# Weight loads of a seven-stage attention kernel issued by GpSimd instead of SP

**Profiler page.** One profiled execution on the slowest core, in us unless ns is written; L12 is line 12 of the kernel. 1 busy time (PEld: TensorE's weight loads), 2 busy tenths in 40 slices (PEclk: granted clock), 3 DMA queues, 4 the chain that ended last, 5 costly groups with the idle time before them and its releaser, 6 DMA issues.

```text
span 720.7 us, 11640 instructions; the slowest of 8 cores (693.3 to 720.7 us)
## 1 busy us (share of the span) xinstructions
PE 602.0 (84%) x4224; PEld 487.0 (68%) x4224; DVE 437.7 (61%) x825; ACT 302.1 (42%) x771; POOL 271.8 (38%) x151
## 2 busy tenths in 40 slices
PE   0939999885889989899999999887846677868997
PEld 0726667784569979767777776557834567746985
DVE  5727776545765563456647767454569445695575
ACT  1129997225623211544435445432235411583421
POOL 6603000350047775734335543110335116102585
PEclk9969999995898877788889999898968788897999
DMA  6694210499006546992693766200695056811241
GB/s 184 145 199 111 39 53 1 109 229 238 26 1 193 173 146 181 261 261 74 162 260 97 205 168 165 99 2 0 163 271 165 1 137 176 232 56 59 85 159 50
DMA packets 47321, 96.08 MB, mean 133 GB/s; under 512 B 5280, under 2 KB 26400, under 8 KB 47264
## 3 DMA queue, kind: packets, MB, share of 16 engines
q1 hardware_dynamic: 47264, 95.34, 48.3%
HBM read 78.02 MB, written 17.30 MB: 132 GB/s over the span
## 4 chain that ended last, share of the span: by engine, by line
PE 56%; DVE 16%; DMA 11%; issue 7%; SPq 4%; ACT 4%; POOL 0%; ACTq 0%; DVEq 0%; POOLq 0%
PE in L381 8%; PE in L383 7%; PE in L382 7%; PE turn L1260 6%; PE mix L1295 6%; DMA q_stack<-scratch_q_l 6%; PE score L1246 5%; DMA scratch_q_l<-chunk_parts 3%; PE score L1234 3%; DVE probs L993 2%; DVE probs L996 2%; SPq L643 2%; PE score L1116 2%; PE in L1295 2%; PE score L381 2%
## 5 line engine op out<-in xcount | busy, mean ns | idle before, releaser
L742 POOL TENSOR_TENSOR w_low<-w_raw,w_high 128x1024 fp32r<-128x1024 f32 (+1 forms) x88 | 208.5, 2375 | 132.2 <-DVE w_high L895 128.0
L739 POOL TENSOR_SCALAR w_high<-w_raw 128x1024 fp32r<-128x1024 f32 (+1 forms) x50 | 51.5, 1031 | 279.6 <-PE in L383 150.3
L805 ACT ACTIVATE probs<-score,neg_max 128x512 f32<-128x512 f32 x128 | 89.0, 696 | 65.0 <-DVE neg_max L984 63.9
L1260 PE MATMUL turn<-ident,probs 128*128 128x128 f32 x560 | 96.2, 300 | 11.9 <-ACT probs L805 11.6
L984 DVE TENSOR_REDUCE neg_max<-score 128x1 f32<-128x512 f32 x128 | 84.7, 683 | 21.6 <-PE score L1234 14.2
L1260 PEld LDWEIGHTS turn<-ident,probs 128*128 128x128 f32 x560 | 75.4, 154 | 30.0 <-ACT probs L805 16.9
L815 ACT ACTIVATE turned<-turn 128x512 f32<-128x512 f32 x105 | 62.5, 596 | 42.9 <-PE turn L1260 42.6
L805 ACT ACTIVATE probs<-probs,neg_max 128x256 f32<-128x256 f32 x96 | 48.0, 501 | 49.6 <-DVE neg_max L996 49.5
L1295 PE MATMUL mix<-turned,v 128*32 128x128 f32 (+2 forms) x608 | 60.1, 368 | 2.2 <-DVE mixed L1027 2.2
L1246 PE MATMUL score<-k_stack,q_stack 128*128 128x512 f32 x128 | 49.2, 473 | 8.1 <-DMA q_stack<-scratch_q_l 8.1
L946 DVE CAST chunk_parts<-chunk 128x512 fp32r<-128x512 f32 x32 | 18.9, 589 | 57.9 <-ACT chunk L785 27.1
(11 more groups left out here) (148 smaller groups left out, 1442.9 us busy)
## 6 DMA issues: line engine op xcount, KB each, us to landing
w_raw<-in_weights SPq DMA_DIRECT2D x82, 512.0 KB, 6.4
k_stack<-scratch_k_l SPq DMA_DIRECT2D x16, 512.0 KB, 7.7
scratch_k_l<-chunk_parts SPq DMA_DIRECT2D x10, 512.0 KB, 3.7
scratch_q_l<-chunk_parts SPq DMA_DIRECT2D x10, 512.0 KB, 6.4
k_stack<-scratch_k_l SPq DMA_DIRECT2D x32, 128.0 KB, 5.1
q_stack<-scratch_q_l SPq DMA_DIRECT2D x16, 256.0 KB, 6.9
q_stack<-scratch_q_l SPq DMA_DIRECT2D x24, 128.0 KB, 4.8
k_stack<-scratch_k_l3s SPq DMA_DIRECT2D x16, 128.0 KB, 6.2
```

The lines of the kernel that those rows point to most:

```text
L742: nc.gpsimd.tensor_tensor(low, src, raw(high), ALU.subtract).then_inc(w_ready, 1)
L805: ins = nc.scalar.activation(probs[:, u % PROB_SLOTS, e * st.keys:(e + 1) * st.keys], src[:, e * st.keys:(e + 1) * st.keys], ACT.Exp, scal ...
L1260: ins = nc.tensor.transpose(turn_bank(st, i)[:, a:a + P], probs[:, u % PROB_SLOTS, b:b + P], ident[:, :])
```

**Starting point.**

| what | value |
|---|---|
| time, median of 3 runs | 716.44 us (715.83 to 718.32) |
| profiled execution, its own time | 722.44 us |
| span of its slowest core (core 1); all cores | 720.7 us; 693.3 to 720.7 us |
| mean granted TensorE clock, core 1; all cores | 0.882; 0.880 to 0.922 |
| busy: TensorE, VectorE, ScalarE, GpSimd | 602.0, 437.7, 302.1, 271.8 us |
| chain that ended last: TensorE, VectorE, DMA, SP's queue | 56%, 16%, 11%, 4% |
| weight loads: number of 512 KB, median to landing | 82, 6.4 us |
| M1 runs at about, M3 at about | 213 to 262 us, 668 to 721 us |

**Task.**

```python
# L0: 16 channels a head, over 512 positions; no norm
q, k, v = Wq @ x, Wk @ ctx, Wv @ ctx
x = Wo @ attention(q, k, v) + bo[:, None] + x
# L1: 32 channels a head, layer norm first; M1: the MLP behind it
h = attention(ln(x) @ q_w + q_b, ctx.T @ k_w + k_b, ctx.T @ v_w + v_b) @ cproj_w + cproj_b + x
x = h + gelu(ln(h) @ fc_w + fc_b) @ proj_w + proj_b        # 512 -> 2048 -> 512
# L2: 64 channels a head; q, k, v each the sum of a projection of x and one of ctx; norm behind it
...
# L3S: masked self-attention, 32 channels a head; L3C: the same over ctx; M3: a second MLP
...
```

**Modification.** The weight loads move from SP's block to GpSimd's. GpSimd issues the first four at its start, ahead of its memsets, and each later one behind the last split of the load that held its raw slot, once that split's semaphore has counted. The stacks' stores and loads, the context, x, constants, masks and the result stay on SP.

```diff
@@ SP's block
-                last_piece = {ld: n for n, ld, _, _ in PIECES.values()}
-                def load(ld):
-                    if ld >= RAW_LOADS:
-                        sp.wait_ge(w_ready, last_piece[ld - RAW_LOADS] + 1)
-                    sp.dma_start(w_raw[:, ld % RAW_LOADS, 0:LOADS[ld]], t["weights"][ld, :, 0:LOADS[ld]]
-                                 ).then_inc(w_loaded[ld % RAW_LOADS], 16)
-                load(0)
...
                     if kind == "load":
-                        if i:
-                            load(i)
                         continue
@@ GpSimd's block
+                def load(ld):
+                    nc.gpsimd.dma_start(w_raw[:, ld % RAW_LOADS, 0:LOADS[ld]], t["weights"][ld, :, 0:LOADS[ld]]
+                                        ).then_inc(w_loaded[ld % RAW_LOADS], 16)
+                for ld in range(RAW_LOADS):
+                    load(ld)
                 nc.gpsimd.memset(eps_col[:, :], EPS).then_inc(setup, 1)
...
+                last_piece = {ld: n for n, ld, _, _ in PIECES.values()}
...
                     nc.gpsimd.tensor_tensor(low, src, raw(high), ALU.subtract).then_inc(w_ready, 1)
+                    nxt = ld + RAW_LOADS
+                    if last_piece[ld] == n and nxt < len(LOADS):
+                        pool.wait_ge(w_ready, n + 1)
+                        load(nxt)
```

**Estimate beforehand.** The prediction took the path to be mostly TensorE's matmuls and the softmax, with almost nothing waiting for weights as such. It summed 716.4 + 5 (MLP issues) + 1 (start) - 3 (attention starts) = 719.4 us, range 707 to 733.

**After the run.** Change in run time: +3.4%.

The changed kernel took 742.15 us (median of four runs, 740.15 to 752.63) against 716.43 us: 1.0345 times the time before, 95% interval 1.0314 to 1.0376. Ratios, and the single times given of an experiment, are of executions that ran undisturbed; a median beside one may contain disturbed ones. The forecast was 719.4 us in a range of 707 to 733.

The account below looks back on a forecast made before the run.

Parts of the forecast that it names:

- the waits that the change removes: GpSimd's 129.3 us of waiting for weight loads and SP's 118.3 us before occupied slots, claimed largely off the path.
- GpSimd's issues in the MLPs: About 21 loads in two MLPs, 9 to 21 us of issuing, more than half absorbed; 5 us added to the path.
- The start: At kernel start, four weight loads contend with the context and x from the first microsecond; 1 us added.
- The gain of 3 us at the attention starts: Over five attention starts, weight loads no longer sit ahead of the stacks on SP; 3 us taken back.
- The way to 708 us: Opposite case: stacks overtake weights at attention starts, issues fit GpSimd's idle time, some 8 us off; over 0.3% faster: 0.35.

**Why the prediction was wrong.**

The forecast was 3 us slower; the kernel became 25.7 us slower (742.15 against 716.43).

**What bounds the kernel.** The prediction said that almost nothing waits for weights and that the waits that the change removes are largely off the path. That held: GpSimd's wait for weight loads fell from 129.3 to 5.1 us and the kernel got no faster for it. (TensorE's wait for a split in the last MLP, called the only one, was one of two, 0.8 and 0.7 us.)

**The step that failed** is the one behind it: waits off the path were taken as costing and giving nothing. The late raw loads had kept part of GpSimd's splits away from the moment in which VectorE forms the parts (high and low) of the q and k chunks. With the loads early, a split starts when TensorE releases its slot, which is when the projection of a chunk ends and VectorE's work on it begins. VectorE's subtraction does not run beside GpSimd's: it took about 2.75 us next to one and 0.69 us alone, and 18 of the program's 32 such subtractions were long instead of 10. This is the main cause, some 12 to 15 of the 25 us. With the splits in L2 and L3S held until VectorE had formed the parts, and nothing else added, the kernel fell to 726.9 us (1.013 times the time before, against 1.0345). That is 15 us, of which some 3.6 (by one execution of each) are no loss of the change: the wait left 4 long subtractions, fewer than the 10 of the kernel before. With only the loads' issues moved away from the parts the subtractions stayed long and the kernel stayed at 737.9 us. The loads' traffic may add to the loss: of 24 us by which L2's chunks reach their stacks later, 20 lie in forming the parts and some 4 in the transfers. With nearly all weight traffic taken out the changed kernel took 719.7 and 721.4 us with the long subtractions still there; what the kernel before would gain by that was not run, so the traffic's share of the 25 us stays open. The prediction had no term for the collision, although the kernel before showed the price: a subtraction of 2.76 us beside a split, directly before one of 0.69 us without.

**GpSimd's issues in the MLPs** were put at 5 us. The mechanism was right, the size too small: with those loads on SP the kernel came back by 8 us, to 734.0 us, and a pair of splits in the last MLP from 7.29 to 6.22 us. An issue of 0.57 to 0.98 us together with 0.30 us of waiting for the split before it took more than the 0.7 us idle per pair. The count was low too: GpSimd issued 25 loads in the two MLPs, not about 21.

**The start** was put at 1 us. The first scores came 7 us later. With four loads issued at once the key mask landed 4 us later; with those loads put back on SP the mask was early again, but the q stack took 15.1 us to land instead of 11.3 and only 2.4 us came off, uncertain by more than that.

**The gain of 3 us at the attention starts** did not come: L2's and L3S's first scores came 4 us later each. L1's attention did get 6 us shorter, and the stretch from L3S's first scores to those of L3C 5 us; with all three edits undone together the first went back and half of the second, and what made them was not traced.

**The way to 708 us**, issues fitting into GpSimd's idle time and stacks overtaking the weights, fails on both halves: in the last MLP no idle time was left, and in L2 the stores of the k and q chunks landed after 5.3 and 6.0 us at the median instead of 3.1 and 5.3.

All three undone at once (splits held, MLP loads and first four loads on SP) gave 716.3 us, 1.000 times the time before, with 54 loads still on GpSimd. This does not show that GpSimd's queue is free: L0's and L2's first scores still came 3.6 and 3.2 us later than before, made up for by attention stages that the held splits made shorter than before. What the kernel before would gain from holding its splits was not run.

**What to carry to other kernels.**

Before taking away a wait of an engine that is off the path, look at what it will do in the time set free, and at which other engine's rows get longer beside it: one row of 2.76 us next to the same row at 0.69 us is the warning. An early load is worth nothing if its consumer then runs against the critical engine; here holding the consumer brought 15 us, moving the load some 3, within the uncertainty. Issues on a computing engine cost time as soon as they exceed its idle time: here a pair of splits went from 6.22 to 7.29 us.

**What the runs showed of the hardware.**

VectorE's subtraction of two SBUF operands waits out a subtraction of GpSimd that began before it: 0.69 us became 2.73 to 2.77 us, to 0.55 us after the end of GpSimd's 2.42 to 2.46 us. VectorE's reduction of scores from PSUM did not suffer: 683 ns on average over 128 before and 682 after, and the 49 that ran wholly inside a subtraction of GpSimd (changed kernel, all cores) took 684. The Trainium skill, page "SBUF — State Buffer", section "Who interferes with whom", says that a VectorE instruction with two SBUF inputs contends with a GpSimd instruction that reads SBUF, and that one with at most one SBUF input, outside the two-port modes, does not. The Trainium skill, same page, section "SBUF: two separate sides", says that the one that starts first keeps the shared ports for the whole instruction and the other blocks. The trace agrees: the long subtraction outlasts GpSimd's by 0.55 us, and the reduction stayed short.

A weight load issued by GpSimd took a median of 0.60 us on that engine, and 0.98 us in M3 in turn with 0.57, where SP's took 0.43 in the kernel before; the 82 that followed a split also waited 0.3 us each, 24.3 us in all, for the split to be counted. The loads themselves landed in 4.7 us at the median, against 6.4 from SP before.
